# Expert rows that arrive transposed by their load instead of being transposed on TensorE

## The chip, the cores and the metric

The kernel runs on one core of one Trainium2 chip. The metric is the time of one execution on the device, in microseconds (us). Before the change the median of three runs is 1084.32 us (1080.74 to 1084.51). The core has five engines with queues of their own: TensorE (PE; its weight loads are shown as PEld), VectorE (DVE), ScalarE (ACT), GpSimd (POOL) and SyncE (SP), which issues most DMA transfers here.

## What is computed

Three layers follow each other on 4096 tokens (4 x 1024) of width 192: an embedding, an attention block with a feed-forward part, and a mixture of 16 experts of width 384. Expert 0 is applied to every token; each token also takes the three best of the other 15. The change lies in the experts:

```python
scores = xf @ gate_w + gate_b                 # (4096, 16)
scores = scores.at[:, :K_SHARED].set(NEG_INF) # K_SHARED = 1
probs = jax.nn.softmax(scores, axis=-1)
topv, topi = jax.lax.top_k(probs, K_ROUTE)    # K_ROUTE = 3
combine = combine.at[jnp.arange(T)[:, None], topi].add(topv)
combine = combine.at[:, :K_SHARED].add(1.0)
h = jnp.einsum('td,edh->eth', xf, fc1_w) + fc1_b[:, None, :]
h = jax.nn.gelu(h, approximate=False)
mu = h.mean(-1, keepdims=True)
var = h.var(-1, keepdims=True)
h = (h - mu) * jax.lax.rsqrt(var + LN_EPS) * ln_w[:, None, :] + ln_b[:, None, :]
y = jnp.einsum('eth,ehd->etd', h, fc2_w) + fc2_b[:, None, :]
out = jnp.einsum('te,etd->td', combine, y)
...
h = h + _L0_ffn_ref(_layernorm(h, axis=-1), L0_ffn_gate_w, ...)
```

## The kernel before, in words

**Feed-forward stage (`ffn`).** Tokens are worked in 8 groups of 4 x 128. For each group a row per token is made in `xp` (fp16): 512 columns hold the token in a high and a low part and two columns of ones, and 8 more hold numbers: the three experts picked, three places where the results go, and the token's place (held twice). SyncE stores the first 512 columns of a group to `x_rows` in HBM (line 1323). GpSimd scatters whole rows of 520 columns to the regions of the picked experts, 12 indirect DMAs per group (line 1360).

**Expert stage (`experts`).** 142 tiles of 128 rows: 8 tiles of the shared expert 0, then 110 routed tiles (`RT`), then the other 24 shared tiles (from `LAST` = 118). All engines step through the tiles, each at its own distance behind: in step n TensorE does, in this order, the transposes of tile n (line 1995), the first product of tile n - 1 (line 2006), the second product of tile n - 3 (line 2019) and the transposes of the hidden values of tile n - 2 (line 2039). Turns of 8 steps are unrolled; turns 3 to 13 are a loop on every engine, in which the expert's weights are addressed by a register, and numbers of experts are read twice in a turn (line 1957).

One tile passes like this. SyncE reads the tile's place from `r_of` (line 1865) and loads 128 rows into one of 8 buffers of `xin` (line 1872); before it may, VectorE must have read the numbers of the tile 16 places earlier (`e_dest`), and TensorE must have transposed the tile 8 places earlier (`e_xT`). TensorE transposes four blocks of 128 columns into one PSUM bank; VectorE copies the bank to `exT`, two buffers (line 2253). The first product takes five matmuls with `exT` as the weights. ScalarE applies Gelu (line 2069) and makes the high half (line 2072), VectorE takes the statistics (line 2268) and makes the low half (line 2270). TensorE transposes both (line 2039), ScalarE and VectorE copy them to `hT` (lines 2077 and 2276), and nine matmuls follow (line 2019). GpSimd makes the factor of the layer norm (lines 1920 and 1928). For routed tiles ScalarE scales the result, and GpSimd scatters it to `y_tok` (line 1932) at places that VectorE computes from the numbers in `xin`, four tiles at a time (`destinations`).

From step `LAST + 8` on, the three routed results of each token are fetched from `y_tok` (SyncE, line 1856), scaled (ScalarE, line 2060) and added (VectorE 2170, GpSimd lines 1905 and 1908), and the output is stored (line 1854). Fetches and stores stand in SyncE's queue between the row loads of the last tiles.

Before the experts, GpSimd writes zeros behind the rows of each region, 15 indirect DMAs (line 1896); no routed row may be loaded before these have landed (`t_padded`).

## Time and profile before

| | |
|---|---|
| median of three runs | 1084.32 us (1080.74 to 1084.51) |
| the profiled execution | 1083.29 us, of which the span of the trace is 1081.6 us |
| busy share of the span | PE 79%, PEld 57%, DVE 73%, ACT 54%, POOL 64% |
| mean granted TensorE clock | 0.929 of full speed |
| bytes moved | 79.79 MB, mean 74 GB/s |

The span begins at the first instruction of the trace; what lies around it makes the execution 1.7 us longer. Times within the trace are counted from the span's start. The experts begin at about 662 us. A busy share is a mean over stages with different limits, so each stage is read by itself.

### The profile page before, as it was taken

The page shows a single profiled execution, that of the slowest core. Times are in us where ns is not written, and L with a number is a line of the kernel's source. Part 1 is how long each engine was busy: PE and PEld are TensorE (multiplying, and loading weights), DVE is VectorE, ACT ScalarE, POOL GpSimd, SP SyncE. Part 2 cuts the span into 40 slices and gives each one's busy share as a digit, 9 for nine tenths or more (in the row PEclk, how much of TensorE's full clock was granted, in tenths as well). Part 3 has the DMA queues.
Part 4 walks back from the last instruction along what each step waited for, and adds up shares of the span by engine and source line. Part 5 has one row for each costly group of instructions (what it writes and reads, how often), then busy time and mean ns, then how long its engine had stood idle before and what let it go on. Part 6 is the DMA issues. An engine that isn't in the chain of part 4 may idle for free. (4 is left out here: it accounts for less than half of the span.)

```text
span 1081.6 us, 29016 instructions
## 1 busy us (share of the span) xinstructions
PE 858.3 (79%) x7781; PEld 619.3 (57%) x7782; DVE 791.1 (73%) x2415; ACT 586.2 (54%) x1327; POOL 688.9 (64%) x944
## 2 busy tenths in 40 slices
PE   3998278888888888398888611799999999999862
PEld 1665157666766677256555411566667666677641
DVE  4799568888888886357877823688877777778982
ACT  3588334444444443456566210566666667677872
POOL 6685257777777774204677674456667676677695
PEclk9999679999999998599999955899999999999997
DMA  7950000000000000102233233223222323233782
GB/s 181 273 138 15 1 1 2 0 0 0 0 0 0 0 0 2 44 21 70 91 109 110 98 123 98 77 64 89 85 87 86 89 86 95 82 93 100 213 248 81
DMA packets 72575, 79.79 MB, mean 74 GB/s; under 512 B 12410, under 2 KB 66006, under 8 KB 72502
## 3 DMA queue, kind: packets, MB, share of 16 engines
q1 hardware_dynamic: 59386, 49.96, 17.0%
q0 software_dynamic: 12256, 28.89, 8.2%
q8 instruction: 33, 0.54, 0.2%
q14 instruction: 40, 0.33, 0.1%
q10 hardware_dynamic: 860, 0.08, 0.1%
HBM read 45.76 MB, written 33.06 MB: 73 GB/s over the span
## 5 line engine op out<-in xcount | busy, mean ns | idle before, releaser
L2019 PE MATMUL bank<-W,hT 128*128 (+1 forms) x1278 | 151.8, 251 | 19.4 <-issue 7.7
L2019 PEld LDWEIGHTS bank<-W,hT 128*128 128x128 f16 x1278 | 107.3, 97 | 74.7 <-issue 39.6
L2006 PE MATMUL bank<-W,exT 128*128 (+3 forms) x710 | 141.8, 331 | 0.6
L958 POOL TENSOR_TENSOR rn<-ms,neghalf 128x24 f32<-128x24 f32 x32 | 133.4, 4168 | 3.3 <-POOL ms L955 1.2
L1932 POOL DMA_INDIRECT y_tok<-y,dest_i x110 | 117.0, 1064 | 21.6 <-issue 21.6
L2268 DVE BATCH_NORM_STATS2 est<-h 128x6 f32<-128x384 f32 x142 | 79.2, 558 | 57.4 <-ACT h L2069 55.9
L1360 POOL DMA_INDIRECT x_rows<-xp,slot_i x96 | 95.8, 998 | 34.7 <-issue 27.6
L2069 ACT ACTIVATE h<-bank 128x384 f32<-128x384 f32 x142 | 69.5, 489 | 67.8 <-PE bank L2006 63.3
L2077 ACT ACTIVATE hT<-bank 128x384 f16<-128x384 f16 x142 | 69.5, 490 | 52.2 <-PE bank L2039 49.5
L1479 PE MATMUL bank<-xnT,w 96*128 96x512 f16 x384 | 87.6, 386 | 2.0 <-ACT xnT L1452 2.0
L1928 POOL TENSOR_TENSOR ers<-eva,neghalf 128x1 f32<-128x1 f32 x142 | 80.6, 567 | 12.0 <-POOL eva L1920 0.2
L2006 PEld LDWEIGHTS bank<-W,exT 128*128 128x128 f16 (+1 forms) x710 | 64.4, 99 | 33.3 <-issue 6.2
L1920 POOL TENSOR_SCALAR eva<-emv 128x1 f32<-128x1 f32 x142 | 28.4, 200 | 84.9 <-DVE emv L2282 55.5
L2270 DVE SCALAR_TENSOR_TENSOR hp<-h,hp 128x384 f16<-128x384 f32 x142 | 80.4, 566 | 0.0
L2072 ACT ACTIVATE hp<-h 128x384 f16<-128x384 f32 x142 | 74.3, 523 | 4.5
L2039 PE MATMUL bank<-ident,hp 128*128 128x128 f16 x852 | 71.7, 221 | 0.0
L1995 PE MATMUL bank<-ident,xin 128*128 128x128 f16 x568 | 56.3, 223 | 15.4 <-DVE exT L2253 7.6
L1134 DVE TENSOR_TENSOR att<-bank,mats 128x384 f32<-128x384 f32 x128 | 65.2, 551 | 2.5 <-PE bank L1040 1.9
L1040 PE MATMUL bank<-qkT 16*128 16x128 f32 x768 | 60.8, 289 | 5.9 <-issue 2.8
L1479 PEld LDWEIGHTS bank<-xnT,w 96*128 96x128 f16 x384 | 38.0, 100 | 46.1 <-issue 3.2
L2253 DVE COPY exT<-bank 128x512 f16<-128x512 f16 x142 | 58.0, 408 | 5.3 <-issue 2.6
L1040 PEld LDWEIGHTS bank<-qkT 16*128 16x128 f32 x768 | 48.6, 188 | 20.2 <-issue 18.9
(324 smaller groups left out, 2040.5 us busy)
## 6 DMA issues: line engine op xcount, KB each, us to landing
xin<-x_rows SPq DMA_DIRECT2D x110, 130.0 KB, 2.1
x1buf<-y_tok SPq DMA_DIRECT2D x32, 288.0 KB, 3.8
x_rows<-xp SPq DMA_DIRECT2D x8, 512.0 KB, 3.1
xin<-x_rows SPq DMA_DIRECT2D x32, 128.0 KB, 2.7
W<-in_L_ffn_fc_w SPq DMA_DIRECT2D x14, 288.0 KB, 5.8
out<-hbuf SPq DMA_DIRECT2D x32, 96.0 KB, 2.7
W<-in_L_ffn_fc_w SPq DMA_DIRECT2D x14, 192.0 KB, 5.0
W<-in_L_ffn_fc_w SPq DMA_DIRECT2D x28, 96.0 KB, 5.1
```

The source lines that it names most:

```text
L958: pool.tensor_tensor(rn[:], ms[:], v.neghalf[:, 0:NQ], ALU.pow).then_inc(s.a_rn, 1)
L1040: mm = pe.matmul((S0, S1)[jj][:, g * P:(g + 1) * P], qkT[r, 1, g * P:(g + 1) * P], qkT[r, 0, g * P:(g + 1) * P], start=True, stop=True)
L1360: pool.indirect_dma_start(v.x_rows, bass.IndirectOffsetOnAxis(ap=slot_i[:, half, b, k:k + 1], axis=0), xp[:, half, b, :], None).then_inc(f ...
L1479: mm = pe.matmul(dst[:], w12[:, a, q, cols], xnT[:, c, q, :], start=(m == 0 and q == 0), stop=(m == 2 and q == 1))
L1928: pool.tensor_tensor(rs[:, k:k + 1], va[:, k:k + 1], v.neghalf[:, 0:1], ALU.pow).then_inc(s.e_rs, 1)
L1932: pool.indirect_dma_start(v.y_tok, bass.IndirectOffsetOnAxis(ap=dest_i[:, k:k + 1], axis=0), y[:, k % 4, :], None).then_inc(e_out[k % 4], 16)
L2006: mm = pe.matmul(HP[m][:, 0:FH], xT[0:rows, m, c, :], w[0:rows, b, :], start=(j == 0), stop=(j == len(PACKED) - 1))
L2019: mm = pe.matmul(YP[m][:, 0:D], hT[:, m, a, c * P:(c + 1) * P], w[:, b, c, :], start=(j == 0 and c == 0), stop=(j == 2 and c == FK - 1))
L2039: mm = pe.transpose(half_bank(dst, FH)[:, c * P:(c + 1) * P], hp[:, m, a, c * P:(c + 1) * P], v.ident16[:])
L2072: act.activation(hp[:, m, 0, :], h[:, m, :], ACT.Copy, scale=HS).then_inc(s.e_hi, 1)
L2268: dve.bn_stats(st[:, m, :], h[:, m, :]).then_inc(s.e_st, 1)
L2270: dve.scalar_tensor_tensor(hp[:, m, 1, :], h[:, m, :], HS, hp[:, m, 0, :], ALU.mult, ALU.subtract).then_inc(s.e_lo, 1)
```

## The change

The rows become 512 columns wide: the 8 numbers move from columns 512 to 519 into columns 450 to 457, which the products don't use (row 66 to 73 of the fourth block when transposed). The store of line 1323 now carries whole rows, and VectorE waits for that store before it overwrites the numbers in `xp`.

The load of a tile is now a transposing DMA from `x_rows` straight into `exT`, which gets 8 buffers. TensorE's four transposes and VectorE's copy of 512 columns go. For a routed tile one transpose of the fourth block remains, to turn the numbers back (bank `MT`), and VectorE copies 8 of its columns to `xin`, which now holds only those. Shared tiles need neither. SyncE waits for the first product of the tile 8 places earlier (`e_h`) and no longer for `e_dest`; it reads the places of two tiles with one register load, packed in `r_pack`. The rows of the last 24 shared tiles get a buffer of their own, `exS`, and are loaded in the turns 2 to 13, two in each; from tile 118 on no row is loaded at its own step.

```diff
--- before.py
+++ after.py
@@ -55,10 +55,10 @@
 RT = SLOTS // P + (E - 2)
 SHARED_FIRST = 8
 CHUNKS = 4
-META = CHUNKS * P
-XW = META + 2 * TOPK + 2
+XW = CHUNKS * P
 HI1 = D - P
 LO, HIS, ONES = P, P + D, P + D + 2 * (D - P)
+META = ONES + 2
 PACKED = ((0, 0, P), (0, 1, P), (1, 0, P), (2, 2, P), (3, 3, HI1 + 2))
 PI = float(np.pi)
 PRIME = 4
@@ -1320,8 +1320,8 @@
                 for half in range(2):
                     i = j * 2 + half
                     sp.wait_ge(s.f_lo, done(i))
-                    sp.dma_start(v.x_rows[bass.ds(i * (G * P), G * P), 0:META].rearrange("(b p) d -> p b d", p=P),
-                                 xp[:, half, :, 0:META]).then_inc(f_store[half], 16)
+                    sp.dma_start(v.x_rows[bass.ds(i * (G * P), G * P), :].rearrange("(b p) d -> p b d", p=P),
+                                 xp[:, half]).then_inc(f_store[half], 16)
             for store in f_store:
                 sp.wait_ge(store, dma_done(NG // 2 - 1))
 
...
@@ -1630,6 +1630,7 @@
                 dve.wait_ge(s.f_idx, done(i, G, G - 1))
                 pick = picked[:]
                 dve.tensor_scalar(pick, idx8[:, :, 0:TOPK], 1.0, None, ALU.add).then_inc(s.f_pick, 1)
+                dve.wait_ge(f_store[half], dma_done(j))
                 dve.tensor_copy(xp[:, half, :, META + TOPK:META + 2 * TOPK], home[:, bass.ds(i * G, G), :])
                 dve.tensor_copy(v.score3[:, bass.ds(i * G, G), :], top8[:, :, 0:TOPK]).then_inc(s.f_keep, 1)
                 dve.wait_ge(s.f_pick, done(i))
...
@@ -1789,15 +1793,31 @@
         e_in = (s.e_in0, s.e_in1, s.e_in2, s.e_in3, s.e_in4, s.e_in5, s.e_in6, s.e_in7)
         e_out = (s.e_out0, s.e_out1, s.e_out2, s.e_out3)
         c_in = (s.c_in0, s.c_in1, s.c_in2, s.c_in3, s.c_in4, s.c_in5, s.c_in6, s.c_in7)
-        own = dict(dve=(s.e_xTs, s.e_lo, s.e_st, s.e_mv, s.e_hTv, s.e_ysh, s.e_hot, s.e_destf, s.e_dest, s.c_added),
+        own = dict(dve=(s.e_meta, s.e_lo, s.e_st, s.e_mv, s.e_hTv, s.e_ysh, s.e_hot, s.e_destf, s.e_dest, s.c_added),
                    act=(s.e_gelu, s.e_hi, s.e_hTa, s.e_ys),
-                   pe=(s.e_xT, s.e_h, s.e_hT, s.e_y, s.c_bias), pool=(s.e_va, s.e_rs), sp=e_in)
-        XT, HP, HTA, HTV, YP = bank[0], (bank[1], bank[2]), bank[3], bank[4], (bank[5], bank[6])
+                   pe=(s.e_mT, s.e_h, s.e_hT, s.e_y, s.c_bias), pool=(s.e_va, s.e_rs), sp=e_in)
+        MT, HP, HTA, HTV, YP = bank[0], (bank[1], bank[2]), bank[3], bank[4], (bank[5], bank[6])
         SIDE = bank[7]
         block = ctx.enter_context(nc.Block())
 
         def at(n):
             return slice(n, n + 1) if isinstance(n, int) else bass.ds(n, 1)
+
+        TURN_TO = LAST // W
+        TURN_FROM = TURN_TO - AHEAD // 2
+
+        def rows_of(n, k):
+
+            if isinstance(n, int) and n >= LAST:
+                return xS[:, n - LAST]
+            return xT[:, k]
+
+        def wait_rows(eng, n, k, turn):
+
+            if isinstance(n, int) and n >= LAST:
+                eng.wait_ge(s.e_ahead, AHEAD * 16)
+            else:
+                eng.wait_ge(e_in[k], dma_done(turn))
 
         def is_shared(n):
             return isinstance(n, int) and (n < SHARED_FIRST or n >= LAST)
@@ -1855,6 +1875,19 @@
                 if t < NT:
                     sp.dma_start(yk[:, t % YBUF], y_of[t * P:(t + 1) * P]).then_inc(c_in[t % YBUF], 16)
 
+            rows_at = {}
+            ahead_rows = v.x_rows[SHARED_FIRST * P:NT * P, :].rearrange("(u p) c -> u p c", p=P)
+
+            def load_rows(pair):
+
+                _, values = nc.values_load_multi_w_load_instructions(
+                    r_pack[0:1, at(pair)], engines=[mybir.EngineType.SP], min_val=0, max_val=1024 ** 2 - 1,
+                    skip_runtime_bounds_check_because="two places of tiles, each below 1 + 16 * 33")
+                for j in range(2):
+                    row = sp.snap(((values[0] >> (10 * j)) & 1023) << 7)
+                    rows_at[j] = nc.s_assert_within(
+                        row, 0, E * REGION, skip_runtime_bounds_check_because="each place is below 1 + 16 * 33")
+
             def step(tile):
                 if tile(0):
                     n, k, turn = tile(0)
@@ -1862,14 +1895,21 @@
                         bias_rows()
                         sp.wait_ge(s.t_ok, 1)
                         sp.wait_ge(s.t_padded, E * 16)
-                    row = sp.value_load(r_of[0:1, at(n)], min_val=0, max_val=E * REGION)
-
-                    if not is_shared(n) and not (isinstance(n, int) and n < 2 * W):
-                        wait_alone(sp, s.e_dest, done(turn - 2, 2, k // 4))
-                    if not (isinstance(n, int) and n < W):
-                        sp.wait_ge(s.e_xT, done(n) - W)
-                    width = META if is_shared(n) else XW
-                    sp.dma_start(xin[:, k, 0:width], v.x_rows[bass.ds(row, P), 0:width]).then_inc(e_in[k], 16)
+                    if not (isinstance(n, int) and n >= LAST):
+                        if tile.slot % 2 == 0:
+                            load_rows(tile.turn * (W // 2) + tile.slot // 2)
+                        if not (isinstance(n, int) and n < W):
+                            wait_alone(sp, s.e_h, done(n) - W)
+                        sp.dma_start(xT[:, k], v.x_rows[bass.ds(rows_at[tile.slot % 2], P), :],
+                                     transpose=True).then_inc(e_in[k], 16)
+                    if tile.slot % 4 == 3 and not (isinstance(n, int) and not TURN_FROM <= n // W < TURN_TO):
+
+                        u = (tile.turn - TURN_FROM) * 2 + tile.slot // 4
+                        sp.dma_start(xS[:, u] if isinstance(u, int) else
+                                     xS[:, bass.ds(u, 1)].rearrange("p o c t -> p (o c) t"),
+                                     ahead_rows[u] if isinstance(u, int) else
+                                     ahead_rows[bass.ds(u, 1)].rearrange("o p c -> (o p) c"),
+                                     transpose=True).then_inc(s.e_ahead, 16)
 
                 if tile.now is not None and tile.now >= FETCH_FROM:
                     if tile.now == FETCH_FROM:
@@ -1986,24 +2026,21 @@
                     load_pack(tile.turn, tile.slot // 3)
                 if tile.now in (2 * W, 2 * W + 4):
                     turn_stack((tile.now - 2 * W) // 4)
-                if tile(0):
+                if tile(0) and not is_shared(tile(0)[0]):
 
                     n, k, turn = tile(0)
                     pe.wait_ge(e_in[k], dma_done(turn))
-                    pe.wait_ge(s.e_xTs, done(n) - 1)
-                    for c in range(CHUNKS):
-                        mm = pe.transpose(half_bank(XT, META)[:, c * P:(c + 1) * P], xin[:, k, c * P:(c + 1) * P],
-                                          v.ident16[:])
-                    mm.then_inc(s.e_xT, 1)
+                    pe.wait_ge(s.e_meta, done(n - SHARED_FIRST) - 1)
+                    pe.transpose(half_bank(MT, P), xT[:, k, CHUNKS - 1, :], v.ident16[:]).then_inc(s.e_mT, 1)
                 if tile(1):
 
                     n, k, turn = tile(1)
                     m = k % 2
                     w = expert(v.W1, tile, 1).rearrange("p o a n -> p (o a) n")
-                    pe.wait_ge(s.e_xTs, done(n))
+                    wait_rows(pe, n, k, turn)
                     pe.wait_ge(s.e_gelu, done(n) - 2)
                     for j, (c, b, rows) in enumerate(PACKED):
-                        mm = pe.matmul(HP[m][:, 0:FH], xT[0:rows, m, c, :], w[0:rows, b, :],
+                        mm = pe.matmul(HP[m][:, 0:FH], rows_of(n, k)[0:rows, c, :], w[0:rows, b, :],
                                        start=(j == 0), stop=(j == len(PACKED) - 1))
                     mm.then_inc(s.e_h, 1)
                 if tile(3):
@@ -2108,10 +2145,16 @@
                 ins.then_inc(s.t_chain, 1)
                 dve.wait_ge(s.t_chain, n_link[0])
 
+            r_flat = r_of[:].rearrange("p n k -> p (n k)")
+
+            def pack_rows(first, last):
+                two = slice(first // 2, last // 2)
+                link(dve.scalar_tensor_tensor(r_pack[:, two], r_of[:, two, 1], 1024.0, r_of[:, two, 0], ALU.mult, ALU.add))
+
             link(dve.memset(e_row[:], 0.0))
             for at_tile, first, n in ((0, 0, SHARED_FIRST), (LAST, SHARED_FIRST, NT - SHARED_FIRST)):
-                link(dve.tensor_scalar(r_of[:, at_tile:at_tile + n], v.rows[0:1, first:first + n], float(P), None,
-                                       ALU.mult))
+                link(dve.tensor_copy(r_flat[:, at_tile:at_tile + n], v.rows[0:1, first:first + n]))
+                pack_rows(at_tile, at_tile + n)
             dve.sem_inc(s.t_shared, 1)
 
             dve.wait_ge(s.t_cnt, 1)
@@ -2153,7 +2196,8 @@
                 both = e_row[:, j + W - 8:j + W - 8 + TURNS * W].rearrange("p (q w) -> p q w", w=W)[:, :, 0:6:5]
                 link(dve.scalar_tensor_tensor(packs_f[:], packs_f[:], 16.0, both, ALU.mult, ALU.add))
             link(dve.tensor_copy(packs[:], packs_f[:]))
-            link(dve.tensor_copy(r_of[:, SHARED_FIRST:LAST], SIDE[0:1, P:P + RT]))
+            link(dve.tensor_scalar(r_flat[:, SHARED_FIRST:LAST], SIDE[0:1, P:P + RT], 1.0 / P, None, ALU.mult))
+            pack_rows(SHARED_FIRST, LAST)
             dve.sem_inc(s.t_ok, 1)
             link(dve.tensor_copy(e_all[:, SHARED_FIRST:LAST], SIDE[:, 256:256 + RT]))
             dve.sem_inc(s.t_all, 1)
@@ -2177,15 +2221,14 @@
                     count = min(LAST - n, 4)
                 first = k
                 mine = slice(k, k + count)
-                for j in range(count):
-                    dve.wait_ge(e_in[k + j], dma_done(turn))
+                dve.wait_ge(s.e_meta, done(n + count - 1 - SHARED_FIRST))
                 nth = 2 * (turn - 1) + k // 4
                 if not (isinstance(n, int) and n < 2 * W):
                     for j in range(count):
                         dve.wait_ge(e_out[j], (2 * turn + k // 4 - 3) * 16)
-                picks = xin[:, mine, META:META + TOPK]
-                homes = xin[:, mine, META + TOPK:META + 2 * TOPK]
-                place = xin[:, mine, META + 2 * TOPK]
+                picks = xin[:, mine, 0:TOPK]
+                homes = xin[:, mine, TOPK:2 * TOPK]
+                place = xin[:, mine, 2 * TOPK]
                 of_tile = e_all[:, n:n + count] if isinstance(n, int) else e_all[:, bass.ds(n, count)]
                 dve.tensor_tensor(hot[:, mine, :], picks,
                                   of_tile.rearrange("p (t o) -> p t o", o=1).broadcast_to([P, count, TOPK]),
@@ -2246,11 +2289,10 @@
                       13: stack_lo, 14: stack_again}
 
             def step(tile):
-                if tile(0):
+                if tile(0) and not is_shared(tile(0)[0]):
                     n, k, turn = tile(0)
-                    dve.wait_ge(s.e_xT, done(n))
-                    dve.wait_ge(s.e_h, done(n) - 2)
-                    dve.tensor_copy(xT[:, k % 2].rearrange("p c t -> p (c t)"), half_bank(XT, META)).then_inc(s.e_xTs, 1)
+                    dve.wait_ge(s.e_mT, done(n - SHARED_FIRST))
+                    dve.tensor_copy(xin[:, k, :], half_bank(MT, P)[:, HI1 + 2:HI1 + 4 + 2 * TOPK]).then_inc(s.e_meta, 1)
                 if tile(4) and is_shared(tile(4)[0]):
 
                     n, k, turn = tile(4)
```

On TensorE, inside the loop of the routed tiles, at the second step of a turn. Before (`xin` is the loaded tile, `exT` the transposed one, `ident` the unit matrix, `W` the weights):

```order
L1993 REGISTER_ALU
L1995 MATMUL bank<-ident,xin 128x128 x4
L2006 REGISTER_ALU x2
L2006 ISA
L2006 MATMUL bank<-W,exT 128x384
L2006 ISA
L2006 MATMUL bank<-W,exT 128x384 x2
L2006 ISA
```

After:

```order
L2033 REGISTER_ALU
L2034 MATMUL bank<-ident,exT 128x128
L2043 REGISTER_ALU x2
L2043 ISA
L2043 MATMUL bank<-W,exT 128x384
L2043 ISA
L2043 MATMUL bank<-W,exT 128x384 x2
L2043 ISA
```

Four transposes of `xin` became one of `exT`; the rest of the step is as it was.

On VectorE, in the same loop, one step of a tile (`hbuf` is the sum of all results). Before:

```order
L2251 REGISTER_ALU
L2253 COPY exT<-bank 128x512
L2268 BN_STATS est<-h 128x6
L2270 SCALAR_TENSOR_TENSOR hp<-h,hp 128x384
L2276 COPY hT<-bank 128x384
L2282 BN_AGGR emv<-est 128x2
```

After:

```order
L2294 REGISTER_ALU
L2295 COPY xin<-bank 128x8
L91 ISA
L2310 BN_STATS est<-h 128x6
L2312 SCALAR_TENSOR_TENSOR hp<-h,hp 128x384
L2318 COPY hT<-bank 128x384
L2324 BN_AGGR emv<-est 128x2
```

The copy of 512 columns became one of 8 (line 2295); one wait with a value of its own stands behind it.

On SyncE, at the start of the loop. Before:

```order
L1865 TENSOR_LOAD r_of
L1865 ISA x2
L91 ISA
L1870 REGISTER_ALU
L1872 ISA
L1872 DMA xin<-x_rows 128x520
L1865 ISA
L1865 TENSOR_LOAD r_of
L1865 ISA x2
L1870 REGISTER_ALU
L1872 ISA
L1872 DMA xin<-x_rows 128x520
```

After:

```order
L1883 ISA
L1883 TENSOR_LOAD r_pack
L91 ISA
L1903 REGISTER_ALU
L1903 ISA
L1903 DMA_TRANSPOSE exT<-x_rows 128x4x128
L1903 REGISTER_ALU x2
L1903 ISA
L1903 DMA_TRANSPOSE exT<-x_rows 128x4x128
L1908 ISA x2
L1908 DMA_TRANSPOSE exS<-x_rows 128x4x128
```

Each load became a transposing one, and one read of numbers serves two of them. A load to `exS` stands behind every fourth.

## Rows read from the trace of the kernel before

**Rows 1.** The chain of waits in 800 to 900 us, shares by line.
```profile
by line: PE bank L2019 39.8%; PE bank L2006 33.3%; PE bank L2039 12.7%; PE bank L1995 10.2%; issue 4.2%
```

**Rows 2.** Order of time, TensorE, one stretch: start us, us, what.
```profile
858.62 0.39 PE L1995 MATMUL bank<-ident,xin 128*128 128x128 f16 x4
858.85 0.98 PE L2006 MATMUL bank<-W,exT 128*128 x5
...
861.25 0.40 PE L1995 MATMUL bank<-ident,xin 128*128 128x128 f16 x4
861.68 0.98 PE L2006 MATMUL bank<-W,exT 128*128 x5
```

**Rows 3.** Stretches: us, busy us (count) of each engine, TensorE clock, DMA share, GB/s.
```profile
684.00:712.00 28.00, 21.37 (x192) 16.20 (x192) 20.99 (x65) 15.81 (x30) 8.74 (x22) 0.88 0.18 49
...
770.00:991.00 221.00, 212.19 (x2037) 152.16 (x2037) 169.06 (x555) 153.28 (x338) 153.10 (x254) 1.00 0.31 90
...
1013.00:1082.00 69.00, 36.06 (x368) 26.63 (x365) 44.86 (x122) 41.49 (x103) 53.00 (x95) 0.90 0.60 174
```

**Rows 4.** Groups in 770 to 991 us: count | busy, mean ns | idle.
```profile
L1932 POOL DMA_INDIRECT y_tok<-y,dest_i x85 | 90.0, 1059 | 16.8 <-issue 16.8
...
L2253 DVE COPY exT<-bank 128x512 f16<-128x512 f16 x85 | 34.6, 407 | 3.2 <-issue 2.6 <-PE bank L2006 0.4
...
L1995 PE MATMUL bank<-ident,xin 128*128 128x128 f16 x340 | 33.1, 220 | 3.7 <-issue 3.5
```

**Rows 5.** The same stretches, TensorE's transposes of line 1995 alone.
```profile
770.00:991.00 221.00, 32.89 (x340) 21.34 (x340) 1.00 0.31 90
991.00:1013.00 22.00, 3.67 (x40) 2.38 (x37) 1.00 0.50 146
```

**Rows 6.** Stretch 684 to 712 us, instructions on `exT` alone.
```profile
684.00:712.00 28.00, 8.33 (x40) 3.69 (x40) 3.27 (x8) 0.88 0.18 49
```

**Rows 7.** In order of time, GpSimd at the start of the experts.
```profile
664.13 0.61 POOL L1894 DMA_DIRECT2D x_rows<-zero  x1 [1.53 <-DVE pad_i L2121]
...
682.97 0.96 POOL L1896 DMA_INDIRECT x_rows<-zero,pad_i  x1 [0.30 <-issue]
...
684.27 0.58 POOL L1928 TENSOR_TENSOR ers<-eva,neghalf 128x1 f32<-128x1 f32 x1
```

**Rows 8.** The chain of waits in 1020 to 1050 us, shares by line.
```profile
by line: POOL x1buf L1905 32.1%; issue 25.0%; POOL hbuf L1908 18.7%; POOL ers L1928 18.3%; POOL eva L1920 7.2%; POOLq L1907 1.0%; POOLq L93 0.5%
```

**Rows 9.** Groups of instructions in 1013 to 1080 us.
```profile
L1908 POOL TENSOR_TENSOR hbuf<-hbuf,x1buf 128x192 f32<-128x192 f32 x32 | 21.0, 658 | 2.5
L1905 POOL TENSOR_TENSOR x1buf<-x1buf 128x192 f32<-128x192 f32 x32 | 20.3, 635 | 0.0
...
L1995 PE MATMUL bank<-ident,xin 128*128 128x128 f16 x52 | 5.0, 218 | 6.6 <-DVE exT L2253 3.3 <-DMA xin<-x_rows 3.3
```

**Rows 10.** Waits in 1000 to 1082 us: total us, times, longest.
```profile
POOL eva L1920 <- DVE emv L2282: 7.3, 5, 2.0
```

**Rows 11.** DMA queues in 770 to 991 us; issues, median us to landing.
```profile
q1 hardware_dynamic: 12523, 11.56, 20.3%
q0 software_dynamic: 4040, 8.27, 10.6%
...
xin<-x_rows SPq DMA_DIRECT2D x78, 130.0 KB, 2.1
```

**Rows 12.** The page's DMA queue with the smallest packets.
```profile
q10 hardware_dynamic: 860, 0.08, 0.1%
```

**Rows 13.** In order of time, SyncE's queue at the start of the experts.
```profile
663.91 9.05 SPq L1872 DMA_DIRECT2D xin<-x_rows  x8
```

**Rows 14.** Tile `xp`, 600 to 632 us: ns min/median/max, first, last start.
```profile
L1323 SPq DMA_DIRECT2D x_rows<-xp x2: 372/372/373, 605.8 to 624.2; - x2
L1633 DVE COPY xp<-home x2: 170/256/341, 613.8 to 630.2; 128x12 f16<-128x12 f16 x2
...
DMA to landing us min/median/max: 3.0/3.3/3.7
```

17 lines of the change are left out of this document (10 added, 7 removed).

## Prediction

> **What bounds the kernel now.** I read the views from the stage to the step. The chain of waits comes first: in 800 to 900 us, the middle of the routed tiles, it consists of TensorE alone, 95.8% matmuls and 4.2% "issue", and the transposes that the change thins out (line 1995) are 10.2% of it [rows 1]. The stretches agree: in 770 to 991 us TensorE is busy 212.19 of 221 us at a granted clock of 1.00, VectorE 169.06, ScalarE 153.28, GpSimd 153.10, the DMA engines 31% [rows 3]. In that stretch 340 transposes at four a tile are 85 tiles, so a step takes 221 / 85 = 2.60 us and a turn of eight 20.8 us [rows 5]. The copy of line 2253 has 0.41 us of VectorE per tile, and GpSimd's scatter of line 1932, its longest piece, 1.06 us [rows 4]: both fit a step. So the routed tiles go by TensorE. Two other stages don't. From 684 to 712 us the clock is 0.88 and TensorE and VectorE are busy alike (21.37 and 20.99 of 28 us) [rows 3]; VectorE has the softmax of the scores to do beside the tiles. From about 1013 us on GpSimd leads: it is busy 53.00 of 69 us while TensorE has 36.06 [rows 3], and the chain there names only GpSimd and issue time [rows 8].
>
> **TensorE's transposes.** In the order of time the first product starts 0.23 us behind the start of the four transposes in one step (858.62 to 858.85) and 0.43 us behind in another (861.25 to 861.68) [rows 2]. The first is four streams of 0.057 us; in the second the product was late for another reason, the instructions that set its weight address being the nearest, and taking transposes away need not bring it forward by as much. A routed tile keeps one of four. Three streams are 3 x 0.057 = 0.17 us. The chain gives the upper end: 10.2% of 2.60 us is 0.265 us per tile, three quarters of it 0.20 us. As a lower end I take 0.11 us, as if three steps of eight were like the second and gained nothing from it. I take 0.17 us, for the 102 routed tiles outside the stretch from 684 to 712 us: 17.3 us (11.2 to 20.4).
>
> **The 684 to 712 us stretch.** Eight tiles pass, with 8 copies of 3.27 us together [rows 6]. VectorE's copy of 0.41 us becomes one of 8 columns, which by the nearest row, the copy of 12 columns at 170 to 341 ns [rows 14], takes some 0.17 us. Saved is 8 x 0.24 = 1.9 us (1 to 3.3).
>
> **The shared tiles.** For the first eight everything goes, 4 x 0.057 = 0.23 us and more at the low clock, but I count nothing: GpSimd writes its zeros until 682.97 + 0.96 = 683.9 us, and only then makes its first norm factor at 684.27 us, with TensorE's early tiles waiting behind it [rows 7]. In 991 to 1013 us ten tiles pass, with 40 transposes [rows 5], eight of them shared: 8 x 0.23 = 1.8 us (1.5 to 2.3).
>
> **The tail.** GpSimd has 32 + 32 additions of 0.66 and 0.64 us [rows 9], none of which changes. Only what holds GpSimd up can go: it waits 7.3 us for VectorE's `emv` [rows 10], and VectorE loses a copy of 0.41 us per tile; row loads no longer stand between fetches and stores in SyncE's queue, where TensorE waited 3.3 us for them [rows 9]. I take 1.5 us (0 to 4).
>
> **What is added.** VectorE makes two more small operations for `r_pack` before the numbers on which GpSimd's zeros wait; the zeros start at 664.13 us behind `pad_i` [rows 7]. Two at 0.17 us and their semaphores: 0.4 us slower (0.3 to 0.7). VectorE's new wait for the store of `xp` costs nothing: the last store is issued at 624.2 us, lands 3.0 to 3.7 us later, thus by 627.9 us, and the copy that it guards is at 630.2 us [rows 14]; without that cover, the price would be at most 3.7 us, once. The scatters stay 12 per group, and their rows get shorter. On SyncE the wait for `e_dest` goes; `e_h` comes one step later than `e_xT` did, so a load is still issued seven steps, or about 17 us, ahead of its use, against 2.1 us from issue to landing [rows 11].
>
> **The transposing load** is in no row of this trace. What matters is not its latency but what it occupies. A turn issues 8 loads plus 2 for `exS`, ten instead of eight. For 770 to 991 us the plain loads' queue took 20.3% of 16 engines, which is 44.9 us for 87 loads or 0.52 us each, and the results' scatters 10.6%, or 0.28 us each, 2.2 us a turn [rows 11]. The engines therefore allow a turn of 20.8 us up to (20.8 - 2.2) / 10 = 1.86 us per load before it gets slower than it is, and 1.7 us before the gain begins to shrink (a turn of 19.4 us). From below: as a plain load, 0.52 us. From above: 4096 pieces of 32 bytes at the price of the smallest packets on the page, 0.1% of 16 x 1081.6 us over 860 packets = 20 ns, are 82 us over 16 engines, or 5.1 us [rows 12]; between them stand 512 pieces of 256 bytes (128 columns) at the mean packet of the loads' queue, 57 ns, which is 1.8 us [rows 11]. SyncE may be the limit as well: eight plain loads with their register reads took 9.05 us, 1.13 us each [rows 13], so ten at that price are 11.3 us of 19.4. Of these I take the plain load's 0.52 us as the nearest row: the same bytes from the same rows. Then all loads hide.
>
> The Trainium skill, DMA: Bandwidth & Descriptors, section Latency and other measured facts, puts a transposing DMA at 261 GB/s where its middle dimension isn't contiguous; 131 KB would then be 0.5 us, an estimate from that page, and the sum would be the same. No row here shows it. The Trainium skill, Advanced Engine Details and Errata, section DGE: Hardware vs Software, calls transposing through the hardware descriptor path, which is SyncE's, the less efficient of the two ways. No row here shows that either; by that rule the first rival below gains, with its 1112 us.
>
> **The sum.** 17.3 + 1.9 + 1.8 + 1.5 - 0.4 = 22.1 us saved of 1083.3 us, the execution that the trace shows: 1061.2 us. The median of the runs is 1.0 us above that execution, so 1062 us. With all lower ends (11.2 + 1 + 1.5 + 0 - 0.7 = 13 us) it is 1071, with all upper ones (20.4 + 3.3 + 2.3 + 4 - 0.3 = 29.7 us) 1055.
>
> **Rivals.** *The loads become the bound* (slower). Place: SyncE's queue or the 16 engines during the routed tiles. If transposing loads don't overlap one another but pass one at a time, each for the 2.1 us that a plain load needs to land [rows 11], a turn takes 10 x 2.1 + 2.2 = 23.2 us, 2.4 us more than now. Over 110 / 8 = 13.75 turns that is 33 us slower, less the other terms' 1.9 + 1.8 + 1.5 - 0.4 = 4.8: about 1112 us. It decides from 1.86 us per load, and at 5.1 us it would be far worse, 53.2 us a turn or some 1525 us. For it: the middle bound of 1.8 us lies close to the edge, and 10 loads replace 8. Against it: the engines are idle 69% of the time.
>
> *TensorE gives back less* (still faster). The product with a register in its weight address may be late by instructions, not by streams, as the second step of rows 2 suggests, or VectorE's and ScalarE's copies to `hT` may come late once the step is shorter. With 0.05 us a routed tile instead of 0.17 the gain falls by 12.2 us: 1074 us. For it: 4.2% of the chain is issue [rows 1]. Against it: GpSimd, ScalarE and VectorE have 52 us and more to spare in 221 [rows 3].
>
> *Nothing of it counts*, as the tail is GpSimd's and waits for something fixed. That would hold only if the last routed result were not earlier by the same amount, and the chain before the tail is TensorE's own [rows 1]; about 1084 us, and a chance of 0.05.
>
> **How the numbers follow.** The forecast has 0.60, the smaller gain 0.13, no gain 0.05, and the loads as the bound 0.22. A difference under 0.5%, 5.4 us, can't be told from no change here. Faster: 0.60 + 0.13, less 0.03 for gains that end within 5.4 us, 0.70. Same: 0.05 + 0.03 and 0.01 from the slower case, 0.09. Slower: 0.21. The range starts at 1052 us, a little below the upper ends, since a VectorE that is freed may give more than counted. It reaches up past 1074 and 1084 to 1095 us and leaves out most of the slower case, 0.18, and 0.02 below. The likeliest case's own range is 1055 to 1071 us.
>
> **What would show it.** In the profile after: transposes of one per routed tile on TensorE; a turn of 19.4 us in the loop with a chain that is still TensorE's; no wait of TensorE for a load to `exT`; GpSimd's zeros starting some 0.4 us later than before, counted from the start of the experts; the last 69 us shorter by 1 to 2 us. A wait of TensorE's first product for the DMA in most steps would prove the forecast wrong, and a step time unchanged at 2.60 us with idle time put down to issue would speak for the smaller gain.

## The result and the profile after

The changed kernel takes 1076.12 us (median of 6 runs, 1074.07 to 1077.16) against 1084.41 us (6 runs, 1080.74 to 1085.39). The ratio is 0.9925 with an interval of 0.9908 to 0.9942: 8 us faster, where 22 us were forecast. The range held the time; the likeliest case, 1055 to 1071 us, did not. A "turn" with a number behind it is the mean turn of eight tiles in the routed loop (tiles 40 to 112); a ratio is to the kernel before, measured beside that run.

The page, the stretches, the chain (800 to 900 us) and TensorE's waits (770 to 970 us: total us, times, longest) of the kernel after, columns as in the rows of before:

```profile
span 1074.5 us, 27450 instructions
PE 839.1 (78%) x7323; PEld 597.8 (56%) x7324; DVE 751.9 (70%) x2386; ACT 585.2 (54%) x1327; POOL 690.0 (64%) x944
...
684.00:712.00 28.00, 19.76 (x158) 14.78 (x159) 17.18 (x56) 14.00 (x26) 10.02 (x24) 0.82 0.25 62
770.00:991.00 221.00, 207.27 (x1849) 144.87 (x1848) 151.43 (x573) 159.46 (x352) 159.76 (x264) 1.00 0.38 97
...
by line: PE bank L2056 40.8%; PE bank L2043 34.7%; PE bank L2076 13.3%; issue 7.0%; PE bank L2034 3.7%; ACT y L2123 0.4%; ACTq L2122 0.1%; ACT hT L2114 0.0%; ACTq L2105 0.0%; ACTq L2113 0.0%; ACTq L2103 0.0%
...
PE bank L2034 <- issue: 4.3, 9, 0.5
PE bank L2056 <- ACT y L2123: 3.6, 9, 0.4
PE bank L2043 <- issue: 3.0, 10, 0.4
```

The chain in 800 to 900 us is still TensorE's. The transposes' share fell from 10.2% to 3.7%, and issue rose from 4.2% to 7.0% [rows 1]: part of what the transposes took is now time in which TensorE waits for nothing that the profile shows. In 770 to 991 us TensorE has 207.27 busy us where it had 212.19 [rows 3]; the waits name issue first, then ScalarE's `y`. Issue was 3.5 us ahead of line 1995 in all of 770 to 991 [rows 4]. No wait names a load.

I put VectorE's statistics of tile n at a time (one such instruction per tile) and read the lengths between them, in us, from two executions of each kernel. "Begin" is ScalarE's first table load of the expert stage:

```
                    before   again    after   again
begin               661.5    659.7    662.9   663.1
begin to tile 12     51.7     49.2     51.7    51.8
tiles 12 to 116     274.8    274.6    266.9   266.8
tiles 116 to 124     18.2     18.1     17.1    17.2
tile 124 to the end  75.4     75.1     75.8    75.7
```

Nearly the whole gain lies in tiles 12 to 116, and it is 7.9 us: 0.076 us a tile. In the loop a turn took 20.92 us and takes 20.18: 0.09 us a tile in the mean, where the forecast has 0.17.

Where it went stands in the order of time, TensorE after:

```profile
859.07 0.50 PE L2076 MATMUL bank<-ident,hp 128*128 128x128 f16 x6
859.41 0.22 PE L2034 MATMUL bank<-ident,exT 128*128 128x128 f16 x1
859.50 0.99 PE L2043 MATMUL bank<-W,exT 128*128 x5
860.49 1.12 PE L2056 MATMUL bank<-W,hT 128*128 x9
861.45 0.50 PE L2076 MATMUL bank<-ident,hp 128*128 128x128 f16 x6
861.78 0.22 PE L2034 MATMUL bank<-ident,exT 128*128 128x128 f16 x1
861.92 0.98 PE L2043 MATMUL bank<-W,exT 128*128 x5
```

One stream of 0.057 us stands between transpose and first product, and the product starts 0.09 and 0.14 us behind it. Before, four streams filled the 0.23 us in which the same instructions (a wait, the setting of the weight's address) came through [rows 2]. I averaged these distances over the seven or eight turns between 800 and 965 us, for every kernel of this study. P1 is the first product, P2 the second, TH the transposes of the hidden values, TX those of the rows; us per turn of eight steps, from start to start:

```
                          P1>P2  P2>TH  TH>TX  TX>P1  turn
before                     7.59   7.60   3.43   2.33  20.94
before_one_transpose       8.04   7.65   3.33   1.64  20.67
before_short_copy          7.71   7.61   3.25   2.20  20.76
before_short_both          8.24   7.66   3.25   1.33  20.48
after                      7.67   7.56   3.45   1.54  20.22
after_plain_loads          7.70   7.59   3.48   1.44  20.21
after_one_read             7.79   7.52   3.57   1.42  20.30
after_zeros_less_waits     7.88   7.65   3.40   0.98  19.91
queue_order_of_nine        8.10   6.72   3.61   1.31  19.75
queue_early_read           8.06   7.71   3.26   0.82  19.85
queue_less_waits           7.81   7.70   3.16   0.90  19.58
queue_all_three            8.56   6.10   3.39   1.01  19.05
before_all_three           8.31   6.13   3.66   2.02  20.12
static_before              7.63   5.97   3.97   1.81  19.38
static_after               8.30   5.96   3.00   0.50  17.76
```

These averages differ from the 72 tiles' mean in the text by up to 0.2 us, so they tell where a difference lies rather than its last digit. The smallest value that a distance has in any step is 0.82, 0.745, 0.33 and 0.22 (after: 0.06) us: the streams alone. Eight steps of streams are 16.9 us before and 15.6 us after. So TensorE's turn had 4.0 us beyond its streams before, and has 4.6 us after.

### The profile page after: what moved, and what is told of

Same layout as the page of the kernel before. It is cut to its first block and busy times, and to the rows that moved or that the text cites. A ratio compares the mean times of both kernels' runs of the same rounds, so it can differ in the third digit from the quotient of the medians.

```text
span 1074.5 us, 27450 instructions
## 1 busy us (share of the span) xinstructions
PE 839.1 (78%) x7323; PEld 597.8 (56%) x7324; DVE 751.9 (70%) x2386; ACT 585.2 (54%) x1327; POOL 690.0 (64%) x944
## 5 line engine op out<-in xcount | busy, mean ns | idle before, releaser
L2056 PE MATMUL bank<-W,hT 128*128 (+1 forms) x1278 | 154.5, 254 | 33.2 <-DVE hT L2318 13.3
L2056 PEld LDWEIGHTS bank<-W,hT 128*128 128x128 f16 x1278 | 109.5, 99 | 89.3 <-issue 44.5
L2043 PE MATMUL bank<-W,exT 128*128 (+1 forms) x590 | 119.3, 334 | 5.3 <-issue 3.9
L2043 PEld LDWEIGHTS bank<-W,exT 128*128 128x128 f16 x590 | 53.5, 99 | 35.9 <-issue 13.2
L2076 PEld LDWEIGHTS bank<-ident,hp 128*128 128x128 f16 x852 | 57.9, 99 | 4.5 <-DVE hp L2312 2.7
L1040 PEld LDWEIGHTS bank<-qkT 16*128 16x128 f32 x768 | 48.7, 188 | 20.2 <-issue 18.9
L2318 DVE COPY hT<-bank 128x384 f16<-128x384 f16 x142 | 49.8, 351 | 6.9 <-PE bank L2076 6.3
```

Of the source, the lines that this page charges most:

```text
L1040: mm = pe.matmul((S0, S1)[jj][:, g * P:(g + 1) * P], qkT[r, 1, g * P:(g + 1) * P], qkT[r, 0, g * P:(g + 1) * P], start=True, stop=True)
L2043: mm = pe.matmul(HP[m][:, 0:FH], rows_of(n, k)[0:rows, c, :], w[0:rows, b, :], start=(j == 0), stop=(j == len(PACKED) - 1))
L2056: mm = pe.matmul(YP[m][:, 0:D], hT[:, m, a, c * P:(c + 1) * P], w[:, b, c, :], start=(j == 0 and c == 0), stop=(j == 2 and c == FK - 1))
L2076: mm = pe.transpose(half_bank(dst, FH)[:, c * P:(c + 1) * P], hp[:, m, a, c * P:(c + 1) * P], v.ident16[:])
```

## The experiments

**Both kernels again**, unchanged, to see what one execution is worth.

> The kernel before, once more, for a second trace. Between the two traces so far, the one after the change is already 0.95 us late at TensorE's first product with weights, 25 us into the span, where nothing was changed, and 1.41 us late at the first table load of the experts (662.9 against 661.5 us). If that is the spread of executions, this trace differs from the first by up to 1 us at the same place, and the routed tiles still take 20.9 us a turn. If the start is alike to 0.1 us, the 0.95 us belong to the change.

> The changed kernel, once more. Spread: the first product at 24.3 to 25.3 us, the experts' first table load 636.8 to 637.8 us behind it. A turn of the routed tiles takes 20.2 us as in the first trace. If the change costs time in the feed-forward part, the stretch from the first product to the experts' start is again 0.4 us longer than in the kernel before.

Measured: 1083.98 us, ratio 1.0004 (0.9989 to 1.0018), and 1076.29 us, ratio 0.9926 (0.9901 to 0.9951). The turns repeat to 0.02 us, the begin of the experts does not: over all kernels here it lies between 658.0 and 665.5 us. So stages are compared from their own begin.

**Are the transposing loads the cost?** The changed kernel with plain loads (those to `exS` too); VectorE takes the 8 numbers from the loaded rows, and the products get rows that aren't turned.

```diff
-                        sp.dma_start(xT[:, k], v.x_rows[bass.ds(rows_at[tile.slot % 2], P), :],
-                                     transpose=True).then_inc(e_in[k], 16)
+                        sp.dma_start(xT[:, k].rearrange("p c t -> p (c t)"),
+                                     v.x_rows[bass.ds(rows_at[tile.slot % 2], P), :]).then_inc(e_in[k], 16)
...
```

> The changed kernel with plain loads of the same rows in place of the transposing ones, and the numbers copied from the loaded rows; the products get rows that aren't transposed. Theory I: the turn stays at 20.2 us, and the time within 2 us of the changed kernel. Rival L: the turn falls to 19.5 us and the time by 8 us or more, since SyncE's queue is busy 0.35 us a load instead of 1.19 us.

Measured: 1077.0 us, ratio 0.9942 (0.9921 to 0.9963), turn 20.16 us. The loads' tile `exT` in the kernel after, the loads' queue in 770 to 970 us, and then the same of this run:

```profile
L1903 SPq DMA_TRANSPOSE exT<-x_rows x118: 1146/1190/2070, 665.4 to 964.2; - x118
...
q1 hardware_dynamic: 52224, 12.60, 28.1%
```

```profile
L1903 SPq DMA_DIRECT2D exT<-x_rows x118: 332/337/385, 664.9 to 963.4; - x118
...
q1 hardware_dynamic: 13680, 12.46, 21.2%
```

A transposing load holds SyncE's queue for 1.19 us instead of 0.34, and by bytes (131 KB a load) the 200 us hold 96 of them, or 95 plain ones: 0.281 x 200 / 96 = 0.59 us of the 16 engines instead of 0.212 x 200 / 95 = 0.45. Ten in a turn are 11.9 us of SyncE and 5.9 us of the engines, in 20.2. All of it hides, and taking it away brings nothing.

**Which work was worth what?** The kernel before with one transpose of four for routed tiles, with a copy of 8 columns of 512, and with both (routed tiles' products take old columns).

```diff
-                    for c in range(CHUNKS):
+                    for c in range(CHUNKS) if is_shared(n) else (CHUNKS - 1,):
...
-                    dve.tensor_copy(xT[:, k % 2].rearrange("p c t -> p (c t)"), half_bank(XT, META)).then_inc(s.e_xTs, 1)
+                    if is_shared(n):
+                        dve.tensor_copy(xT[:, k % 2].rearrange("p c t -> p (c t)"), half_bank(XT, META)).then_inc(s.e_xTs, 1)
+                    else:
+                        dve.tensor_copy(xT[:, k % 2, CHUNKS - 1, 0:8],
+                                        half_bank(XT, META)[:, (CHUNKS - 1) * P:(CHUNKS - 1) * P + 8]).then_inc(s.e_xTs, 1)
```

> The kernel before, with one transpose (the fourth block) instead of four for each routed tile; rows and copies stay, so the products of routed tiles get wrong rows. Theory I, instructions: TensorE is paced by the instructions that read and set the weight address; transposes are cover for them, so three fewer give 0.09 us a tile, 20.2 us a turn, as in the changed kernel, and about 9 us in all. Rival L, loads: the transposing loads (1.19 us of SyncE each) or the copy take back half of the gain; then this kernel, which has plain loads, saves the full 0.17 us a tile, 19.5 us a turn, and about 18 us. Rival C, the chain over ScalarE and GpSimd: like theory I, but with waits of TensorE for ScalarE's copies and results in most steps, not issue time.

> The kernel before with one edit: for routed tiles VectorE copies 8 columns of the transposed rows to exT instead of 512, so that the products of routed tiles take old columns; all four transposes, the loads and the waits stay. The turn of the routed loop was 20.92 us before and 20.18 us after; one transpose instead of four, alone, gave 20.66 us. Theory A (the two parts add up: transposes 0.26 us of a turn, the VectorE copy the remaining 0.48 us): turn 20.4 us (20.3 to 20.55), ratio 0.994. Theory B (the copy counts only once TensorE's transposes are gone as well, since each covers the other): turn 20.8 us or more, ratio 0.999. Theory C (the copy alone is the cause of all of it, the transposes only cover the register reads): turn 20.2 us, ratio 0.992.

> The kernel before with two edits: for routed tiles TensorE makes one transpose of four and VectorE copies 8 columns instead of 512 (their products take old columns). Loads, packs and the two buffers of exT stay as before. Theory A (the step is shorter by the work taken from TensorE and VectorE, wherever the loads go): turn 20.2 us (20.1 to 20.3) as in the changed kernel, and a ratio of 0.992 to 0.994. Theory B (something else in the changed kernel, its eight buffers or its loads that don't wait for VectorE, gives part of it): turn 20.4 us or more. Theory C (the transposing loads take something from the changed kernel): turn 20.0 us or less.

Measured: 1079.8 us, 0.9972 (0.9959 to 0.9986), turn 20.66; 1078.42 us, 0.9965 (0.995 to 0.9979), turn 20.74; 1076.87 us, 0.9942 (0.9925 to 0.9959), turn 20.45. One by one they save 0.26 and 0.18 us a turn, together 0.47, so they add up, and neither is worth its own length. For the transposes no theory had the size (20.2 or 19.5 us forecast, 20.66 measured); for the copy the value lies between theories A and B; for both together theory B holds, 20.4 us or more. With three streams gone, 8 x 0.17 = 1.36 us, TX>P1 falls by 0.69 only and P1>P2 rises by 0.45. The second product has a new wait there, for ScalarE's `y`; in 800 to 965 us, with one transpose and then with both edits:

```profile
PE bank L2019 <- ACT y L2086: 1.7, 8, 0.2
...
PE bank L2019 <- ACT y L2086: 4.8, 16, 0.4
```

These are 0.2 and 0.6 us a turn. The remaining 0.27 us to the changed kernel's 20.18 come from neither edit. Left of the difference are, above all, the eight buffers that loads fill, so that the first product no longer waits for VectorE; no run isolates them, but the traces show in which step they count. The mean time from one first product to the next, tiles 40 to 112, by the step of the turn in which it ends:

```
step                  0     1     2     3     4     5     6     7    turn
before              3.26  2.40  2.80  2.49  2.32  2.82  2.60  2.24  20.92
before_short_both   3.26  2.24  2.73  2.64  2.08  2.72  2.55  2.23  20.45
after               3.40  2.20  2.81  2.65  2.14  2.40  2.40  2.17  20.18
```

The gain isn't spread evenly. Steps 1, 4 and 6 gained 0.18 to 0.20 us, the price of three streams; steps 0 and 3, which begin with the register reads, became 0.14 and 0.16 us longer. The largest gain, 0.42 us, is in step 5. That is the second step of rows 2. Before the change, VectorE does six small operations of `destinations` (the last at 860.60) ahead of the copy that this step needs, and TensorE's transposes wait for the copy:

```profile
860.60 0.16 DVE L2203 TENSOR_TENSOR dest_i<-dest_f,spilt 128x4 int32<-128x4 f32 x1
860.77 0.42 DVE L2253 COPY exT<-bank 128x512 f16<-128x512 f16 x1
861.25 0.23 PEld L1995 LDWEIGHTS bank<-ident,xin 128*128 128x128 f16 x4 [0.16 <-DVE exT L2253]
```

**Is it the registers and addresses?** Both kernels with routed tiles on expert 1's weights, so that TensorE neither reads the packs nor sets an expert's address (the results of routed tiles are those of expert 1).

```diff
-                pack = packs[0:1, at(q), part:part + 1].rearrange("p o k -> p (o k)")
...
+                return
...
-                return w[:, bass.ds(experts_of[n if isinstance(n, int) else tile.slot - behind], 1)]
+                return w[:, 1:2]
```

> The kernel before, with all routed tiles on the weights of expert 1 and no reads of expert numbers on TensorE; the results of routed tiles are those of one expert. Theory I: without instructions for the weight address a routed step is as fast as its streams and the next engine allow, 2.1 to 2.2 us, 17 to 17.6 us a turn instead of 20.9, some 45 us in all. Rival C: the chain stays, and the turn is above 19.5 us.

> The same in the changed kernel. Theory I: 1.95 to 2.1 us a step, 15.6 to 16.8 us a turn instead of 20.2; by how much it beats the kernel before with one expert tells what the transposes are worth where no instruction bounds TensorE: up to 0.17 us a tile, less if GpSimd's 2.0 us a tile (factor, scatter and issue time) come to bound. Rival C: above 19 us a turn.

Measured, one execution each and so without an interval: 1063.73 and 1047.73 us; turns 19.39 and 17.93 us. Here the change gives 1.46 us a turn, 0.18 us a tile, the price of its three streams and a little more. Theory I, by which registers and addresses cost the kernel before some 45 us, fell: from the 1084.0 us measured beside it, it is 20 us. Both turns lie between the theories, 19.39 just below the 19.5 us of rival C. In order of time, in static_after:

```profile
849.83 0.90 PE L2053 MATMUL bank<-W,hT 128*128 128x192 f16 x9
850.57 0.50 PE L2073 MATMUL bank<-ident,hp 128*128 128x128 f16 x6
850.90 0.22 PE L2031 MATMUL bank<-ident,exT 128*128 128x128 f16 x1
850.96 0.98 PE L2040 MATMUL bank<-W,exT 128*128 128x384 f16 x5
```

From transpose to product 0.06 us, and the nine matmuls take 0.74 us, where the kernel after needs 0.96 (860.49 to 861.45 above). So the instructions between the matmuls cost 0.21 us a tile in the second product, in both kernels, and the cover that such instructions had ahead of the first product is what the change took away.

**The register reads.** Both packs of a turn with one read, in place of two:

```diff
+                if part == 0:
+                    pack = packs[0:1, at(q), 0:2].rearrange("p o k -> p (o k)")
...
+                    both[:] = values
```

> The changed kernel, with both packs of expert numbers read at the start of a turn by one instruction instead of two at the first and fourth step. Theory I: at the fourth step the product starts 0.33 us behind the transpose instead of 0.11, and the transposes before it are held 0.1 us; both go: 0.3 us a turn, 3 to 5 us in all. If the second register read costs as much in one instruction, nothing is gained. Rival C: nothing is gained, another wait takes over.

Measured: 1077.45 us, ratio 0.9938 (0.9922 to 0.9954), turn 20.24 us: nothing gained. From statistics to statistics, the step of the second read became 0.41 us shorter (2.65 to 2.24) and the turn's longest, that of the first read, 0.25 us longer (3.52 to 3.76); the rest went to other steps.

**The start.** GpSimd's zeros, 7 ahead of the first norm factor and 2 behind each of the next four:

```diff
-            for e in range(1, E):
...
+            pads(1, 8)
...
+                if tile.now is not None:
+                    pads(8 + 2 * tile.now, 10 + 2 * tile.now)
```

> The changed kernel, with 7 of the 15 scatters of zeros ahead of GpSimd's tiles and 2 behind each of its next four steps. In the changed kernel TensorE has nothing to do from 682.5 to 688.4 us, as all factors of the first tiles wait behind the zeros, and then runs at half clock to 693 us; tile 8 is 1.5 us later against the kernel before than tile 4. Theory Z: that idle time has eaten what the first tiles saved; spread out, it goes, and tile 12 is 2 to 5 us earlier. Rival: the routed loads wait for the last zeros, which now come some 3 us later, so that tile 8 isn't earlier and the time is the same or up to 3 us longer.

Measured: 1073.5 us, ratio 0.9912 (0.9897 to 0.9926); tile 4 comes 20.6 us behind the begin instead of 26.3, tile 12 48.6 instead of 51.7. That is theory Z, with a part of its rival: of the 5.7 us at tile 4, 2.6 are gone by tile 12, since TensorE now waits for the first routed rows, whose loads wait for the last zeros:

```profile
695.19 0.29 PE L2038 MATMUL bank<-ident,exT 128*128 128x128 f16 x1 [7.00 <-DMA exT<-x_rows]
```

In the kernel before, TensorE's wait for the zeros, and in the kernel after GpSimd's last zeros, TensorE (order of time), and two stretches:

```profile
686.67 0.90 PE L2019 MATMUL bank<-W,hT 128*128 128x192 f16 x9 [2.57 <-DVE hT L2276]
...
684.65 0.96 POOL L1936 DMA_INDIRECT x_rows<-zero,pad_i  x1 [0.30 <-issue]
685.68 0.19 POOL L1960 TENSOR_SCALAR eva<-emv 128x1 f32<-128x1 f32 x1
...
681.55 0.98 PE L2043 MATMUL bank<-W,exT 128*128 128x384 f16 x5
688.36 1.60 PE L2056 MATMUL bank<-W,hT 128*128 128x192 f16 x9 [5.83 <-DVE hT L2318]
689.75 0.84 PE L2076 MATMUL bank<-ident,hp 128*128 128x128 f16 x6
690.39 1.80 PE L2043 MATMUL bank<-W,exT 128*128 128x384 f16 x5
...
682.00:688.00 6.00, 0.53 (x4) 0.10 (x1) 1.35 (x4) 1.25 (x3) 4.86 (x8) 0.85 0.23 90
688.00:692.00 4.00, 3.64 (x21) 2.69 (x22) 2.92 (x9) 0.49 (x1) 2.02 (x6) 0.50 0.29 66
```

TensorE is early, idles 5.83 us (before: 2.57) until GpSimd is through, and then has a granted clock of 0.50, the lower of its two levels: a first product takes 1.80 us instead of 0.98. To part the wait from the clock, 30 matmuls that nothing reads were put into the gap:

```diff
+                if tile.now == 5:
+                    for _ in range(30):
+                        pe.matmul(MT[:, P:P + FH], v.ident16[:], v.W1[:, 0:1].rearrange("p o a n -> p (o a) n")[:, 0, :],
+                                  start=True, stop=True)
```

> The changed kernel with 30 matmuls more, of 384 columns into a bank that nothing reads, on TensorE in step 5 of the expert stage, where it idles 5.8 us before the second product of 688.36 us (some 30 x 0.16 = 4.8 us of work in that gap). Theory A (the first products behind that gap cost more because the granted clock fell while TensorE idled): the first product behind it takes 0.98 us instead of 1.80 us, and tile 12 stands 1 to 1.5 us nearer to the experts' start than the 51.7 us of the changed kernel; ratio 0.991 to 0.992. Theory B (the tiles there wait for VectorE and GpSimd whatever the clock): tile 12 at 51.5 to 52 us, ratio 0.9926 unchanged. Theory C (the fillers push the second product back): tile 12 at 52.5 us or later.

```profile
684.94 5.04 PE L2048 MATMUL bank<-W,ident 128*128 128x384 f16 x30
690.94 0.90 PE L2060 MATMUL bank<-W,hT 128*128 128x192 f16 x9 [0.96 <-DVE hT L2322]
691.68 0.50 PE L2080 MATMUL bank<-ident,hp 128*128 128x128 f16 x6
692.01 0.98 PE L2043 MATMUL bank<-W,exT 128*128 128x384 f16 x5
...
685.00:690.00 5.00, 4.98 (x31) 2.77 (x29) 0.77 (x2) 1.01 (x2) 4.07 (x7) 1.00 0.27 105
690.00:694.00 4.00, 2.93 (x32) 2.41 (x33) 3.79 (x12) 1.43 (x3) 2.49 (x7) 1.00 0.29 66
```

The clock stays at 1.00, the product behind the gap takes 0.98 us, and tile 12 comes 50.7 us behind the begin, 1.1 us nearer: theory A's size there. In the time of the whole kernel (1076.01 us, ratio 0.9933, 0.9908 to 0.9958) that can't be told from nothing.

**Is it TensorE's own queue?** The spread zeros, and the wait for a routed tile's load ahead of its first product gone, which the transpose of the same tile has already waited for:

```diff
-                    wait_rows(pe, n, k, turn)
+                    if is_shared(n):
+                        wait_rows(pe, n, k, turn)
```

> The changed kernel with GpSimd's zeros spread as in the earlier run (7 first, then 2 behind each of the next 4 steps of GpSimd; that run had a ratio of 0.9912), and in addition TensorE's first product of a routed tile without its wait for the load, which the one transpose of the same tile has already waited for. The output is the reference's. Theory A (each wait on TensorE's queue costs some 0.02 to 0.05 us where the queue has no cover left): turn 19.8 to 20.0 us instead of 20.18, ratio 0.988 to 0.990. Theory B (a wait that is already met costs nothing): turn 20.15 to 20.2 us, ratio 0.9912 as before.

Measured: 1070.04 us, ratio 0.9882 (0.9859 to 0.9904), turn 19.92 us. In order of time:

```profile
852.30 0.22 PE L2038 MATMUL bank<-ident,exT 128*128 128x128 f16 x1
852.36 0.98 PE L2048 MATMUL bank<-W,exT 128*128 x5
```

The turn with the spread zeros alone is 20.18 us. One wait that was long met cost 0.05 us between transpose and product, 0.06 us where 0.11 is usual after, and 0.26 us a turn or 0.03 us a tile in all: theory A. TX>P1 is now 1.35 us below before, 0.17 us a tile. That is the forecast's price to the digit, but P1>P2 gave 0.29 us back.

On this kernel, three more edits one by one, and then all three. The nine matmuls in another order (two with the same weights' block stand together, so that an address is set ahead of every first or second one in place of six in a row); the second register read moved from the begin of step 3 to between the products of step 2; and three more met waits gone.

```diff
-                    for j, (a, b) in enumerate(PAIRS):
-                        for c in range(FK):
+                    for c in range(FK):
+                        for j, (a, b) in enumerate(((0, 0), (1, 0), (0, 1))):
...
-                if tile.slot in (0, 3):
-                    load_pack(tile.turn, tile.slot // 3)
+                if tile.slot == 0:
+                    load_pack(tile.turn, 0)
...
+                if tile.slot == 2:
+                    load_pack(tile.turn, 1)
...
+                    if is_shared(n):
+                        pe.wait_ge(s.e_gelu, done(n) - 2)
...
+                    if is_shared(n):
+                        pe.wait_ge(s.e_hTa, done(n) - 1)
+                        pe.wait_ge(s.e_hTv, done(n) - 1)
```

> The kernel of the run after_zeros_less_waits (1070 us, ratio 0.9882, turn 19.92 us), with the nine matmuls of the second product in another order: the two that take the same block of the weights stand next to each other, so that an instruction that sets an address stands ahead of every second or third matmul and no longer ahead of each of six in a row. The numbers of instructions don't change. The nine take 0.96 us here and 0.745 us in the kernels without such instructions. Theory A (TensorE's queue is what costs: an instruction without a stream over it is paid in full): 0.85 to 0.90 us for the nine, turn 19.2 to 19.6 us, ratio 0.981 to 0.985. Theory B (what costs is the number of instructions, whatever their order, or the address itself): 0.96 us, turn and ratio unchanged. Theory C (the step is by now bound by ScalarE's and VectorE's copies): the nine shorter, but the second product waits as much longer; turn 19.8 to 19.9 us.

> The kernel of the run after_zeros_less_waits, with TensorE's second register read of a turn (the numbers of five experts, with the shifts behind it) moved from the start of step 3 to between the first and the second product of step 2. From the transposes of the hidden values to the first product step 3 takes 0.47 + 0.22 = 0.69 us, others 0.39 us. Theory A (a read behind 0.81 us of queued streams is covered in part): step 3 at 0.39 to 0.45 us, step 2 longer by 0 to 0.15 us, turn 19.65 to 19.8 us, ratio 0.9855 to 0.987. Theory B (a read waits until TensorE's queue is empty, wherever it stands): turn 19.9 us, ratio 0.988.

> The kernel of the run after_zeros_less_waits, with three more waits of TensorE gone for routed tiles, each met by an earlier wait of the same queue: the one for Gelu ahead of the first product and the two for the copies to hT ahead of the transposes of the hidden values. The output is the reference's. Theory A (each wait costs 0.05 us or more, as the load's did: 0.11 to 0.06 us between the transpose and the first product): 0.15 us a tile, turn 18.7 to 19.2 us, ratio 0.975 to 0.98. Theory B (only waits that have no stream over them cost, and these three have: 0.06 us from the transpose to the first product and 0.33 us for the six transposes are streams alone): turn 19.85 to 19.92 us, ratio 0.988. Theory C (they cost a little each, 0.01 to 0.03 us): turn 19.5 to 19.8 us.

> The three edits of the runs queue_order_of_nine, queue_early_read and queue_less_waits together. The output is the reference's. Theory A (they add up, as parts of one queue): the turn is shorter than 19.92 us by the sum of the three gains, 19.0 to 19.3 us, ratio 0.979 to 0.983. Theory B (ScalarE's and VectorE's copies take over as the bound): less than the best of them and the next together, turn 19.4 us or more.

Measured: 1067.19 us, 0.9855 (0.9835 to 0.9876), turn 19.75; 1069.58 us, 0.9885 (0.9864 to 0.9905), turn 19.87; 1065.77 us, 0.9853 (0.9825 to 0.9881), turn 19.61; all three 1059.32 us, 0.9794 (0.9776 to 0.9812), turn 19.09. The other order made the nine 0.12 us shorter, a little more than theory A has (6.72 / 8 = 0.84 us), but 0.76 of these 0.93 us a turn came back in the three other distances, each of which grew; the turn, 19.75, lies between theory A (19.6 at most) and theory C (19.8 at least), by which the copies hold the step. The early read took 0.13 + 0.16 us from step 3 and left 0.05 of it as a gain, less than theory A. The three waits had seemed covered, and they gave 0.31 us, as theory C has it: 0.01 us for each of the 24 in a turn. Alone the three are worth 0.17, 0.05 and 0.31 us, together 0.83. The turn lies in theory A's range (19.0 to 19.3), but not for its reason: the sum, 0.53, would have given 19.39. No theory had more than the sum. In order of time with all three:

```profile
851.80 0.91 PE L2064 MATMUL bank<-W,hT 128*128 x9
852.55 0.50 PE L2085 MATMUL bank<-ident,hp 128*128 128x128 f16 x6
852.88 0.22 PE L2038 MATMUL bank<-ident,exT 128*128 128x128 f16 x1
852.98 0.99 PE L2049 MATMUL bank<-W,exT 128*128 x5
```

The nine matmuls take 0.75 us here, as without any address (static_after), which the order alone did not give them.

At last the same edits, as far as they fit, in the kernel before:

> The kernel before with the edits of the run queue_all_three that it can take: the nine matmuls in the other order, the second register read in step 2, three met waits gone (Gelu's, and the two for the copies to hT), the zeros spread over GpSimd's first steps. The output is the reference's. The loads, the four transposes and the copy of 512 columns are as before, and the wait for this copy stays, since nothing else covers it. The changed kernel with these edits has a turn of 19.09 us and a ratio of 0.9794. Theory A (the forecast's price of three streams was right, and only the queue had hidden a part of it): the changed kernel's 19.09 us is 8 x 0.17 us or more better than this one, turn 20.4 to 20.6 us, ratio 0.990 to 0.993. Theory B (the edits give the same in both, 1.1 us a turn): turn 19.8 to 19.9 us, ratio 0.982 to 0.986. Theory C (the four transposes had covered the queue, so that the edits give nothing here): turn 20.8 us or more, ratio 0.995 or more, the zeros' 3 us alone.

Measured: 1074.57 us, ratio 0.992 (0.9897 to 0.9943), turn 20.11 us, between theories A and B. The edits are worth 0.81 us a turn before and, with the load's wait, 1.09 us after. The change itself gives 20.11 - 19.09 = 1.02 us a turn, 0.13 us a tile, between the 0.09 of the kernels as they were and the 0.18 of those without addresses. The spread zeros gained nothing at this kernel's start: tile 12 comes 52.5 us behind the begin. All three edits on the changed kernel make the fastest version here with the right output, 1059.32 us.

## Why the forecast was wrong

- *Routed tiles, 17.3 us: the step that failed.* "Three streams are 3 x 0.057 = 0.17 us" was priced as if a stream less were time less in each step. Measured 0.09 us a tile in the loop and 7.9 us for tiles 12 to 116, below even the lower bound of 0.11 us. Of the 0.74 us a turn, 0.42 lie in the one step where VectorE's copy had been late. The rival "TensorE gives back less" came nearest, and for its first reason: the product was late by instructions. Of its two causes for it, the traces show the first (0.11 us from transpose to product, 0.06 with one wait less). The second, late copies to `hT`, no wait in 800 to 965 us shows; there TensorE waits for ScalarE's `y`, 3.2 us or 0.4 a turn, where before it had 2.2 us of issue ahead of the same product. The working also misread the second step of rows 2: the transposes ahead of its product had waited for VectorE's copy (with the copy short, the distance from transpose to product in this step fell from 0.41 to 0.32 us), and just there the change gained 0.42 us, where the lower bound counted nothing. And it took 4.2% of issue as small. What it should have asked is what else came through the queue under the three streams.
- *VectorE's copy* was counted at nothing in the routed tiles, since it fits a step and VectorE had room in the mean. Behind six operations of `destinations` in the same queue it came late, once a turn. Alone it gave 0.18 us a turn.
- *684 to 712 us, 1.9 us:* nothing, and rather a small loss. From the begin to tile 12 both kernels take 51.7 us in their first executions, and the second of before took 49.2. In all profiled executions with the zeros where they were, and without the fillers, it is 49.2 to 51.7 us in six without the change (mean 50.4) and 51.5 to 51.8 in five with it (mean 51.7). VectorE has 17.18 busy us there where it had 20.99, so its work did go, as counted. But the zeros, which I had seen as the limit of the first tiles, set the start of this stretch too, and TensorE came out of their wait at a granted clock of 0.50 (after a wait of 2.57 us, before, at 1.00), 0.82 in this stretch where it was 0.88. A gap that grows ahead of a fixed point costs clock behind it: that mechanism was missing.
- *Added operations, 0.4 us:* right in size. The zeros' preparation starts 3.05 us behind the begin (665.92 - 662.87), before 2.68 (664.13 - 661.45).
- *Shared tiles 116 to 124, 1.8 us:* measured 1.0.
- *Tail, 1.5 us:* nothing; it is 0.4 to 0.5 us longer, just below its range. GpSimd's wait for `emv` fell from 7.3 to 4.7 us, as forecast, but its 64 additions start at 1006.1 and the last at 1063.4 us, 57.3 us; before it was 56.9. The chain there (1020 to 1045 us) is GpSimd's and issue, as before [rows 8]. So the wait was not what held GpSimd's additions up; what took its place is not shown further:

```profile
by line: POOL x1buf L1945 35.1%; issue 22.2%; POOL hbuf L1948 19.0%; POOL ers L1968 17.8%; POOL eva L1960 7.4%; POOLq L1947 1.0%; POOLq L93 0.4%
```

- *Loads, the slower rival:* wrong, for the reason given against it. They are far under the 1.7 us at which the gain would shrink. The plain load's 0.52 us as the nearest row was 0.07 us low. The Trainium skill, DMA: Bandwidth & Descriptors, section Latency and other measured facts, led to an estimate of 0.5 us; the trace has 0.59 us. The Trainium skill, Advanced Engine Details and Errata, section DGE: Hardware vs Software, compares the two ways of transposing; no run here takes the other way. Against a plain load on the same queue a transposing one took 0.59 in place of 0.45 us of the engines and 1.19 in place of 0.34 us of SyncE, and the price was hidden, so the first rival gained nothing by it.
- *VectorE's wait for the store of `xp`:* cost nothing, no wait of VectorE names it.

Summed from the begin: 7.9 + 1.0 + 0 - 0.5 = 8.4 us with the first execution of before, some 3 us less with the second, where the start was 2.5 us quicker; the medians say 8.3. The begin itself is at a mean of 663.5 us over twelve executions with the change and 661.5 us over seven without. Some of this is the chance of single executions. Whether the change makes it later in part, no run settles.

What stays open besides: why the queue edits give more together than apart, and which instruction costs what. That the queue runs ahead of the streams when it can, and that a lead gained in one place is spent in another, would fit all of it, but no view shows such a lead.

## What to carry to other kernels

A matmul taken away is worth its stream only if nothing else came through the engine's queue under it. Look at the start-to-start distances around it: if they equal the streams (four times 0.057 = 0.23 us), the waits, register and address instructions behind them are hidden, and will appear as issue time when the streams go; take met waits out and spread address settings in the same edit. Look at the steps one by one: an engine with room in the mean can still be late in one of eight, when a burst of other work stands ahead in its queue. And where an engine is made early ahead of a fixed point, move the fixed point as well, or the gap costs it its clock.

## What was not expected of the hardware

- A wait that is already met cost TensorE 0.05 us ahead of the first product, where no stream covers it (0.11 to 0.06 us); an address for each of six matmuls in a row makes nine of them take 0.96 us in place of 0.75.
- A transposing DMA of 128 rows by 512 columns holds SyncE 1.19 us (plain: 0.34), and moves its bytes in some 540 packets (52224 for 96 loads) against 144 (13680 for 95).
- TensorE at a granted clock of 0.85 over 6 us, of which it was busy 0.53, was at 0.50 in the next 4 us; with 5.04 us of matmuls in the gap it stayed at 1.00.
